# Recurrent turns: low part of h on POOL behind the f32 state, VectorE's cell directly behind i times g

## The diff under test

POOL makes the low part directly after the f32 state of its half is written, and then h times c of the next turn for the same half; for the first full turn it makes h times c of both halves first, as before. VectorE no longer makes the low part between i times g and the cell. `low_part` was there already, for a path that does not run in this measurement.

```diff
             for t in range(HIDDEN + 1, DONE + 1):
                 n = t - HIDDEN
                 for q in range(2):
-
-                    if n - 1 + q > 0:
-                        pool.wait_ge(c_ready[1 - q], n - 1 + q)
-                    if n > 1:
-                        pool.wait_ge(h_ready[q], n - 1)
-                    old_part(q, h_before(t), c_before(t))
+                    if n == 1:
+                        old_part(q, h_before(t), c_before(t))
+                for q in range(2):
+                    if t < DONE:
+                        low_part(q, h_after(t), n)
+                        pool.wait_ge(c_ready[q], n)
+                        old_part(q, h_before(t + 1), c_before(t + 1))
...
-            def state_low(q, t):
-                c0, c1 = COLS[q]
-                dve.wait_ge(h_ready[q], t - HIDDEN)
-                dve.wait_ge(hi_ready[q], t - HIDDEN)
-                nc.vector.tensor_tensor(h16[:, 1, :, c0:c1], h_after(t)[:, :, c0:c1], h16[:, 0, :, c0:c1],
-                                        ALU.subtract).then_inc(lo_ready[q], 1)
...
                 for q in range(2):
                     new_part(q, n)
-                    if q == 0 and n > 1:
-                        state_low(1, t - 1)
-                    elif q == 1 and t < DONE:
-                        state_low(0, t)
                     cell_after(q)
```

## The computation

```python
def step(carry, xs):
    h, c = carry
    xi_t, xf_t, xg_t, xo_t = xs
    i_t = jax.nn.sigmoid(xi_t + h @ V_i)
    f_t = jax.nn.sigmoid(xf_t + h @ V_f)
    g_t = jnp.tanh(xg_t + h @ V_c)
    o_t = jax.nn.sigmoid(xo_t + h @ V_o)
    c_new = h * c + i_t * g_t
    h_new = o_t * jnp.tanh(c_new)
    return ((h_new, c_new), h_new)
...
x = x + gnn(layernorm(x), src, dst, ...)
x = x + lstm(layernorm(x)[None], ...)[0]
```

## Where the time went without the edit

| | value |
|---|---|
| median of 3 runs | 496.13 us (495.36 to 498.28) |
| the profiled execution's own time | 495.42 us |
| its span | 493.6 us |
| full turns, cell of the first and of the last half | 356.0 to 483.9 us |
| busy in the span: PE, DVE, ACT, POOL | 420.1, 363.4, 345.9, 173.5 us |
| busy in 440 to 460 us: PE, DVE, ACT, POOL | 18.32, 17.57, 18.63, 5.52 us of 20 |
| share of the chain that ended last: low part L1739, cell L1697 | 5%, 4% |

### One profiled run, no edit

One profiled execution on the slowest core, in us unless ns is written; L12 is line 12 of the kernel. 1 busy time (PEld: TensorE's weight loads), 2 busy tenths in 40 slices (PEclk: granted clock), 3 DMA queues, 4 the chain that ended last, 5 costly groups with the idle time before them and its releaser, 6 DMA issues.

```text
span 493.6 us, 15382 instructions
## 1 busy us (share of the span) xinstructions
PE 420.1 (85%) x6094; PEld 365.6 (74%) x6094; DVE 363.4 (74%) x1157; ACT 345.9 (70%) x894; POOL 173.5 (35%) x313
## 2 busy tenths in 40 slices
PE   2487799978899999999999899997677878999992
PEld 2265577867788888888888788876577777888881
DVE  3869799987788677686776833535577778888884
ACT  1346598456877776777775764556799999999991
POOL 4442600154337345354544523421122222222220
PEclk9999899999999999999999999999999999999996
DMA  8524002320010001000100000000000000110111
GB/s 194 132 52 131 0 2 72 104 90 1 4 51 1 1 1 55 1 1 1 53 2 3 1 22 33 2 1 30 26 3 5 3 3 3 58 35 23 56 56 59
DMA packets 9604, 16.91 MB, mean 34 GB/s; under 512 B 2006, under 2 KB 7451, under 8 KB 9526
## 3 DMA queue, kind: packets, MB, share of 16 engines
q1 hardware_dynamic: 7922, 13.32, 8.7%
q10 hardware_dynamic: 724, 1.67, 1.5%
q0 software_dynamic: 880, 0.86, 0.8%
HBM read 6.23 MB, written 9.61 MB: 32 GB/s over the span
## 4 chain that ended last, share of the span: by engine, by line
DVE 40%; PE 34%; ACT 10%; issue 8%; POOL 6%; DMA 1%; SPq 0%; DVEq 0%; ACTq 0%
PE bank L1144 10%; DVE hots L1489 8%; PE bank L1113 7%; PE bank L1115 7%; ACT tc L946 5%; DVE h L1702 5%; DVE h L1739 5%; DVE c_st L1697 4%; PE bank L1169 3%; DVE h_flat L1702 3%; POOL rstd L658 3%; PE bank L1067 3%; POOL newton L657 2%; PE bank L1097 2%; DVE x_sb L1555 2%
## 5 line engine op out<-in xcount | busy, mean ns | idle before, releaser
L1067 PE MATMUL bank<-hots 128*128 128x125 f16 x625 | 120.6, 220 | 0.2 <-DVE hots L1489 0.2
L1489 DVE TENSOR_TENSOR hots<-iota,kp 128x1024 f16<-128x1024 f16 x157 | 105.6, 701 | 20.0 <-PE bank L1067 17.0
L1236 PE MATMUL bank<-h,V 128*128 128x62 f16 (+1 forms) x2952 | 102.7, 192 | 18.6 <-DVE h L1702 11.1
L1236 PEld LDWEIGHTS bank<-h,V 128*128 128x128 f16 x2952 | 94.9, 97 | 29.6 <-issue 28.0
L1113 PE MATMUL bank<-h_flat,counts 125*128 125x257 f16 x375 | 97.3, 273 | 0.2 <-ACT counts L799 0.2
L1115 PE MATMUL bank<-h_flat,counts 125*128 125x256 f16 x375 | 96.4, 271 | 0.0
L657 POOL TENSOR_SCALAR newton<-rstd,var_eps 125x1 f32<-125x1 f32 x48 | 33.6, 701 | 116.9 <-DVE rstd L1561 114.5
L799 ACT ACTIVATE counts<-bank 125x500 f16<-125x500 f32 x96 | 55.4, 607 | 20.5 <-PE bank L1067 19.0
L1113 PE MATMUL bank<-h_flat,gx 125*128 125x257 f16 x250 | 68.2, 273 | 0.0
L691 POOL TENSOR_TENSOR hc<-h_flat,c_st 128x126 f32<-128x126 f32 x80 | 34.1, 426 | 96.6 <-DVE c_st L1697 91.7
L1115 PE MATMUL bank<-h_flat,gx 125*128 125x256 f16 x250 | 67.4, 270 | 0.0
(11 more groups left out here) (171 smaller groups left out, 795.1 us busy)
## 6 DMA issues: line engine op xcount, KB each, us to landing
h_dram<-h_flat SPq DMA_DIRECT2D x1, 3137.2 KB
x_dram<-x_sb SPq DMA_DIRECT2D x5, 625.0 KB
out_dram<-x_sb SPq DMA_DIRECT2D x4, 560.0 KB
x_sb<-in_x_dram SPq DMA_DIRECT2D x3, 560.0 KB
x_sb<-in_x_dram ACTq DMA_DIRECT2D x2, 560.0 KB
out_dram<-x_sb SPq DMA_DIRECT2D x1, 336.0 KB
out_dram<-x_sb SPq DMA_DIRECT2D x4, 65.0 KB
gx<-in_L_gnn_weight_dram ACTq DMA_DIRECT2D x1, 256.0 KB, 3.8
```

The source lines that it names most:

```text
L1067: nc.tensor.matmul(ps_count[group % 3][:, pos * KEYS:(pos + 1) * KEYS], hots[:, ring, 0, g // 2, :, g % 2], hots[:, ring, 1, g // 2, 0:KEY ...
L1236: mm = nc.tensor.matmul(to[:, (m - m0) * n:(m - m0 + 1) * n], V16[:, v_part, d, m * P:(m + 1) * P], h16[:, h_part, d, c0:c1], start=False, ...
L1489: nc.vector.tensor_tensor(hots[:, k % RING, :, :, :, :].rearrange("p a h n g -> p (a h) n g"), iota[:, :, :].unsqueeze(1).to_broadcast(of) ...
```

## Timing with the edit

Run time went up by 1.2%.

The changed kernel took 503.08 us (median of 4 runs, 501.39 to 504.42), the kernel before 497.2 us beside it; the ratio is 1.0119, with a 95% interval of 1.0066 to 1.0172. So it is slower by about 5.9 us, 3.3 to 8.6 us by that interval. The spans of the two profiled executions differ by the same: 499.5 against 493.6 us.

What follows compares the result with a forecast made beforehand. The prediction took a loop through each half, from products to state, to set the pace. Over 41 full turns, cell and low part summed to -0.4 to +1.6 us; it took +0.4 us, 496.5 us, range 493.3 to 499.8.

Steps and rivals of the forecast that it cites:

- no engine's throughput sets the pace: Full turns: the pace is a loop through each half, products to state; readiness of cell and low part counts, not VectorE's work.
- the sum: 41 full turns, each -0.01 us for the cell and 0 to +0.05 us for the low part: -0.4 to +1.6 us.
- POOL takes 0.41 us for an operation of this size: Low part on POOL: starts 0.08 us after the f32 state, takes 0.41 us, ends at 446.36 as before.
- The term for the low part: Low part's later end on POOL adds 0 to +0.05 us to each full turn.
- a longer subtraction as a risk: POOL's subtraction some 0.05 us longer, or its signal slower, would come into the loop.
- little slack behind the low part: TensorE finishes the 20 products not needing the low part at about 446.51; the low part ends at 446.36.
- the cell waits 0.11 us for i times g wherever it stands: Cell on VectorE starts 0.11 us after i times g ends, 0.40 us after its start instead of 0.41; gains about 0.01 us.
- The cell's term: Cell on VectorE, ready about 0.01 us sooner: -0.01 us in each of 41 full turns.
- The way in which it could have been faster, the halves uncoupled: Low part freed from behind the other half's i times g: each turn gains 0.07 us, 2.9 us in all, giving 493.2 us.

## Review

### Why the prediction was wrong

The forecast was 496.5 us (0.4 us more than the kernel before), 493.3 to 499.8, most likely no difference. Measured were 503.08 us against 497.2 us, a ratio of 1.0119.

**The main cause.** The low part of h ends later on POOL than it did on VectorE, and TensorE stands still for it. It ends 0.63 us after the f32 state instead of 0.49; the 36 products of a half stretch from 1.25 to 1.39 us, and TensorE's weight loads stop in their midst until 0.05 us after the low part has ended. When the changed kernel was left as it is, but with the low part written to a tile that nobody reads and TensorE no longer waiting for it, it took 497.16 us, a ratio of 1.0003 (0.9979 to 1.0026): the loss was gone, with the products at 1.22 us. (0.03 us of that were there to be won before too; they pay for the cell, which ends some 0.03 us later than before.) So the longer cell alone is not the cause: it was as long in that run.

**Why it ends later.** POOL and VectorE block one another. POOL's subtraction starts 0.02 us after VectorE's i times g, which reads two inputs from on-chip memory (SBUF), and takes 0.55 us, where h times c, of the same size, has a median of 0.41 us in the kernel before. In the first full turns of the changed kernel, where i times g of the other half is half through or hasn't begun, the timeline has the same instruction at 0.42 and 0.40 us:

```profile
357.24 0.29 DVE L1692 SCALAR_TENSOR_TENSOR ig<-gate 128x124 f32<-128x124 f32 x1
...
357.38 0.42 POOL L686 TENSOR_TENSOR h<-h_flat,h 128x126 f16<-128x126 f32 x1 [2.51 <-DVE h_flat L1703]
...
358.88 0.40 POOL L686 TENSOR_TENSOR h<-h_flat,h 128x124 f16<-128x124 f32 x1 [0.67 <-DVE h_flat L1703]
...
359.06 0.36 DVE L1692 SCALAR_TENSOR_TENSOR ig<-gate 128x126 f32<-128x126 f32 x1
```

The first starts halfway into i times g, the second before it, and there it is i times g that gets longer (0.36 us). So the subtraction, or its f16 output, is not slow in itself. In 76 of the 78 subtractions of this form POOL's ends 0.25 to 0.30 us after i times g. That the blocking doesn't hang on the kind of operation was shown with h times c alone moved beside VectorE's i times g, the low part left on VectorE: it took 0.53 instead of 0.41 us, VectorE's low part 0.54 instead of 0.28 us, and the kernel 515.79 us, a ratio of 1.0382. The Trainium skill, page "SBUF — State Buffer", section "SBUF: two separate sides", says that VectorE instructions with two SBUF inputs and GpSimd (POOL) instructions that read SBUF contend for a shared port pair, which "is an **exclusive lock**, not a bandwidth split". By that rule the one that starts second waits for the end of the first; the trace agrees on who waits: POOL's operation ends 0.28 us after i times g, wherever within i times g it started, and where POOL's started ahead of it, i times g got longer. It agrees less on how long: POOL's operation, 0.41 us long alone, ends 0.28 us after i times g, not 0.41; the cell, 0.29 us long alone, ends 0.15 us after POOL's operation (443.96, 444.11), not 0.29.

The trace of the kernel before held the sign of this. In the hidden turns POOL has the same small operation twice in one turn, first beside VectorE's i times g (318.69 to 319.12, reported as starting 0.02 us later), then with VectorE idle:

```profile
318.67 0.50 POOL L658 TENSOR_SCALAR rstd<-newton,rstd 125x1 f32<-125x1 f32 x1
...
319.96 0.27 POOL L658 TENSOR_SCALAR rstd<-newton,rstd 125x1 f32<-125x1 f32 x1
```

**The steps, one by one.**

- That no engine's throughput sets the pace, but when the cell and the low part are ready: right. VectorE lost 80 instructions and the kernel got slower; with cell and low part exchanged on VectorE, the same work, it took 524.11 us against 497.31. That run also shows that a delay of the low part counts in each half; the sum had counted it once a turn. 0.32 us later, 82 times, is 26 us.
- That POOL takes 0.41 us for an operation of this size, so that the low part ends when it did: this step failed. The 0.41 us were read from h times c, which began only when VectorE's cell had ended. In the new place it runs beside i times g and takes 0.55 us. The term for the low part was 0 to +0.05 us a turn and measured +0.14 us, 0.07 us in each half turn. The prediction named a longer subtraction as a risk, but had no reason for it and priced it at 0.05 us. The start, 0.08 us after the state, came as forecast, and so did the signal: ScalarE's gate starts 0.51 us after the low part's end in both kernels.
- That there is little slack behind the low part: right. Without the wait the products take 1.22 us, 0.03 us less than in the kernel before, so there was none even there.
- That the cell waits 0.11 us for i times g wherever it stands, and so gains 0.01 us: wrong in both halves. Without any low part, and with POOL idle, the cell started 0.03 us after i times g and ended 0.08 us sooner; the kernel took 493.14 us, a ratio of 0.9921 (0.9899 to 0.9944), though that run also spares TensorE the wait for the low part. The gap of 0.11 us had been taken from a hidden turn with tiles of 250 columns. The kernel before has one cell of the small form directly behind i times g, in its first full turn, and there the gap is 0.04 us:

```profile
355.69 0.29 DVE L1691 SCALAR_TENSOR_TENSOR ig<-gate 128x126 f32<-128x126 f32 x1 [1.25 <-ACT gate L932]
356.02 0.29 DVE L1697 SCALAR_TENSOR_TENSOR c_st<-hc,ig 128x126 f32<-128x126 f32 x1
```

In the changed kernel POOL's subtraction takes this gain away and more: the cell lasts 0.40 us and ends 0.03 us later than before (0.02 us in the median of all halves).
- The sum. The pace is set from the low part of one half to the low part of the other. In a half turn at 443 us of the changed kernel the gate starts 0.51 us after the low part's end and takes 0.47 us, i times g of that half starts 0.10 us later, and the other half's low part ends 0.57 us after that start: 1.65 us. Before, the last term was 0.49 us and the sum 1.57 us. Over all full turns a half turn grew from 1.578 to 1.648 us, 0.14 us a turn and 5.7 us in all, of 5.9 us measured; forecast were -0.01 to +0.04 us a turn. The cell's term is not to be added: it lies on another chain, which is about as long.
- The way in which it could have been faster, the halves uncoupled, did not come about. The low part no longer stands behind the other half's i times g in VectorE's order, but as POOL's subtraction is blocked by it and ends 0.28 us after it, the halves stay coupled. What uncoupled halves would give is not shown.

### What to carry to other kernels

Before work is moved to an engine that looks idle, see what the other engine runs at that very moment. Where both read on-chip memory, a duration read from a place in which the partner was idle (0.41 us) isn't the duration in the new place (0.55 us), and the partner's next instruction grows too. Look in the trace for a place where the two engines overlap already, and read the duration there; here it was 0.50 instead of 0.27 us. And where two halves alternate, follow the chain from one half to the other: a delay that seems to count once a turn may count in every half.

### What the runs showed of the hardware

- POOL and VectorE block one another in both directions, for f32 elementwise operations of only 126 columns: POOL 0.41 to 0.53 or 0.55 us, VectorE's next instruction 0.28 to 0.54 us (low part) or 0.29 to 0.40 us (cell). POOL's blocked operation ends 0.25 to 0.30 us after VectorE's, VectorE's blocked one 0.13 to 0.16 us after POOL's. Beside h times c VectorE's low part lost 0.26 us, and the kernel 18.5 us, with the same instructions on every engine.
- VectorE starts an instruction that waits for its own predecessor's signal 0.03 or 0.04 us after that one's end (124 or 126 columns). Why it was 0.11 us in the hidden turns, which have two waits in that place, was not tried.
